# Four graph layers in one launch: normalized tiles scaled on ScalarE, weights prepared between the first graph's steps, and a new written-out order

### What is the reference?

```python
def _layernorm(x): return (x - m) / jnp.sqrt(v + eps)     # over the 128 features
h = jnp.maximum(_layernorm(x), 0.0); x = x + attention_8_heads(h, adj)     # layer 0
h = jnp.maximum(_layernorm(x), 0.0); x = x + gated_attention(h, adj)       # layer 1
h = jnp.maximum(_layernorm(x), 0.0); x = x + five_gru_steps(h, adj)        # layer 2
h = jnp.maximum(_layernorm(x), 0.0); x = x + conv_and_messages_gru(h)      # layer 3
```

### What does the change do?

The scale step of the normalization moves from DVE to ACT, as hN = x * rstd + shift with shift = -mean * rstd; DVE writes -mean beside the variance, POOL multiplies it by rstd. The preparation is taken apart: loads, products and splits become steps of a strand `weights`, which stand between the steps of graph 0 (and do nothing for the others), each with its own semaphore, and graph 0's input is loaded second. Weight arrays get other staging buffers. `START` and `TURN` are new throughout; the distance between graphs in `START` is 130.310 instead of 130.324. On PE, turn 0 of graph g now stands after the first of the four `weighted` steps of layer 1 of g-1 instead of after all four, and `qk` and `keys` stand before `transpose_out` of g-2. On DVE the last residual addition of g-2 (L1048) now stands after `norm_stats` of turn 2 of g-1.

```diff
-START = (0.000, 130.324, 260.647, 390.971, 521.295, 651.618, 781.942, 912.266, 1042.589,
+START = (0.000, 130.311, 260.611, 390.929, 521.241, 651.553, 781.863, 912.173, 1042.483,
...
+            def inputs(s):
                 load(xin[s][:, :, :], nodes(x, s), loaded["xin"][s])
...
+            load(cols[:, :], cols_d, cols_loaded)
+            inputs(0)
+            load(PT[0][:, 0:2, :].rearrange("p t n -> p (t n)"), fcw, fc_loaded)
+            load(PT[1][:, 0:2, :].rearrange("p t n -> p (t n)"), fpw, fc_loaded)
+            masks(0)
+            load(raw, wraw[:, 0:WALL - WRAW], raw_loaded)
+            load(xin[1][:, 0:2, :].rearrange("p t n -> p (t n)"), wraw[:, WALL - WRAW:WALL - WRAW + 2 * DIM], raw_loaded)
+            load(pre, prew, pre_loaded)
+            load(adjT[1][:, :, :], c2w[:, 0:TILES * NODES].rearrange("p (t n) -> p t n", t=TILES), c2_loaded)
+            load(xin[1][:, 2, :], c2w[:, TILES * NODES:TAPS * DIM], c2_loaded)
+            masks(1)
+            sp.wait_ge(asym_banked, 1)
+            sp.wait_ge(c2_low, 1)
+            inputs(1)
...
                 pool.tensor_tensor(rstd[s][:, :], var[s][:, :], mhalf[:, :], ALU.pow).then_inc(OS["rstd"][s], 1)
+                pool.wait_ge(*own("rstd", g, turn))
+                pool.wait_ge(*own("negm", g, turn))
+                pool.tensor_tensor(shift[s][:, :], negm[s][:, :], rstd[s][:, :], ALU.mult).then_inc(OS["shift"][s], 1)
...
-            pe.wait_ge(w_loaded, 7 * 16)
...
+            def weights(g):
+                yield
+                if g > 0:
+                    return
+                pe.wait_ge(fc_loaded, 2 * 16)
+                pe.wait_ge(setup_dve, 2)
+                for h in range(HEADS):
+                    pe.matmul(B[1][:, 2, 2 * h:2 * h + 2], fcT[:, part(h)], cols[:, CI["qw"]:CI["qw"] + 2])
...
+                yield
+                for h in range(HEADS):
+                    last = pe.matmul(B[1][:, h // 4, (h % 4) * DIM:(h % 4 + 1) * DIM], fcT[:, part(h)], fp[:, part(h)])
+                last.then_inc(m_banked, 1)
+                yield
...
+                pe.matmul(B[1][:, 3, 0:DIM], col("fpb").broadcast_to([P, P]), ident[:, :], start=False, stop=True)\
+                    .then_inc(m_banked, 1)
+                yield
...
+                for layer in range(4):
+                    pe.matmul(B[1][:, layer, 0:3 * DIM], pre[:, part(layer)], pre[:, LAYERS2 * DIM:(LAYERS2 + 3) * DIM])
...
-            in_order("PE", values, keys, heads, layer1, layer2, layer3, taps)
+            in_order("PE", weights, values, keys, heads, layer1, layer2, layer3, taps)
...
-            act.activation(WH[:, 0:WFIRST], stage[0], ACT.Copy).then_inc(w_split, 1)
-            act.activation(WH[:, WFIRST:WALL], stage[1][:, 0:WALL - WFIRST], ACT.Copy).then_inc(w_split, 1)
...
+                act.activation(WH[:, WFIRST:WRAW].rearrange("p (t n) -> p t n", t=2), B[1][:, 0:2, :], ACT.Copy).then_inc(m_high, 1)
+                yield
+                act.wait_ge(raw_ready, 1)
+                act.activation(WH[:, WRAW:WALL], raw, ACT.Copy).then_inc(raw_high, 1)
...
+            def norm_scale(g, turn, src):
+                s = g % SLOTS
+                act.wait_ge(*own("shift", g, turn))
+                for t in range(TILES):
+                    act.activation(hN[s][:, part(t)], src[s][:, t, :], ACT.Identity, bias=shift[s][:, t:t + 1],
+                                   scale=rstd[s][:, t:t + 1]).then_inc(OS["normed"][s], 1)
...
+                dve.tensor_scalar(negm[s][:, :], mv[s][:, :, 0], -1.0, None, ALU.mult).then_inc(OS["negm"][s], 1)
-
-            def norm_scale(g, turn, src):
-                s = g % SLOTS
-                dve.wait_ge(*own("rstd", g, turn))
-                for t in range(TILES):
-                    dve.tensor_scalar(hN[s][:, part(t)], src[s][:, t, :], mv[s][:, t, 0:1], rstd[s][:, t:t + 1],
-                                      ALU.subtract, ALU.mult).then_inc(OS["normed"][s], 1)
```

More of the change, by code:

```diff
@@ L132 @@
[L132 to L138, removed]
@@ L139 @@
-    ("DVE", "tile_copies"): (69.711, 73.710, 76.987, 82.999, 90.021, 94.522, 100.644, 108.178, 115.018, 117.672,
[9 rows of a table removed]
+    ("SP", "transfers"): (195.755, 205.259, 230.869, 257.509, 332.748, 389.403),
+    ("Pool", "inputs"): (114.763, 119.967, 196.110),
+    ("Pool", "normalized"): (164.743, 164.743, 164.743, 165.522, 165.522, 165.522, 166.327, 172.948, 173.877,
[25 rows of a table added]
+    ("Activation", "values"): (129.881, 142.823, 149.092, 162.250, 167.823, 168.346),
+    ("Activation", "weights"): (136.446, 144.317, 171.621, 171.621, 183.143),
@@ new lines @@
+    ("Activation", "softmax"): (161.958, 161.958, 161.958, 164.540, 167.064, 167.967, 171.501, 171.501, 171.501,
[5 rows of a table added]
+    ("Activation", "tile_copies"): (180.283, 183.007, 188.144, 191.734, 199.587, 202.991, 210.210, 213.096, 223.245,
[9 rows of a table added]
+    ("DVE", "values"): (101.192, 147.024, 153.676, 164.343, 165.760, 174.299, 175.420, 198.301),
+    ("DVE", "weights"): (116.034, 132.369, 147.753, 148.158, 150.066, 165.154, 180.186, 190.142, 210.474),
+    ("DVE", "softmax"): (160.521, 160.521, 162.191, 162.191, 170.012, 173.556, 178.281, 178.281, 179.596, 180.126,
+        180.331, 180.888, 194.333, 195.211, 196.001, 196.867, 203.113, 203.113, 204.035, 204.262, 206.394, 208.771,
+        208.776, 211.088, 213.746, 214.895, 217.377, 223.003, 232.917, 236.481, 238.370, 238.722),
@@ L231, in build @@
         var = [sb(f"var{s}", [P, TILES]) for s in SL]
+        negm = [sb(f"negm{s}", [P, TILES]) for s in SL]
+        shift = [sb(f"shift{s}", [P, TILES]) for s in SL]
         rstd = [sb(f"rstd{s}", [P, TILES]) for s in SL]
@@ L469, in W @@
                 return WH[:, a:a + n], WLO[:, a:a + n]
-            pe.wait_ge(w_loaded, 7 * 16)
-            fcT = PT[0][:, 0:2, :].rearrange("p t n -> p (t n)")
-            fp = PT[1][:, 0:2, :].rearrange("p t n -> p (t n)")
-            for h in range(HEADS):
-                pe.matmul(B[0][:, h // 4, (h % 4) * DIM:(h % 4 + 1) * DIM], fcT[:, part(h)], fp[:, part(h)])
-            for h in range(HEADS):
-                pe.matmul(B[0][:, 2, 2 * h:2 * h + 2], fcT[:, part(h)], cols[:, CI["qw"]:CI["qw"] + 2])
@@ L480, in _ @@
-            pe.wait_ge(setup_dve, 2)
-            pe.matmul(B[0][:, 3, 0:HEADS], dcol("qkw").broadcast_to([P, P]), cols[:, 0:HEADS])
-            for h in range(HEADS):
-                pe.matmul(B[1][:, 0, 0:DIM], cols[:, h:h + 1].broadcast_to([P, P]), fp[:, part(h)], start=(h == 0), stop=False)
-            pe.wait_ge(ident_ready, 2)
-            pe.matmul(B[1][:, 0, 0:DIM], col("fpb").broadcast_to([P, P]), ident[:, :], start=False, stop=True)
-            pre = PT[0][:, 2:4, :].rearrange("p t n -> p (t n)")
@@ L531, in values @@
                         pe.wait_ge(*own("residual", g - SLOTS, 3))
+                    if i == 0 and g == 0:
+                        pe.wait_ge(m_low, 1)
                     if i == 2:
@@ L684, in layer2 @@
                     yield
+                    if turn == 0:
+                        pe.wait_ge(wi_low, 1)
                     pe.wait_ge(*after("agg_high", turn))
@@ L841, in layer1 @@
                 yield
+                norm_scale(g, 1, X)
+                yield
                 h_high(g, 1)
@@ L944, in layer3 @@
                 cand_act(g, cell, "bih3n")
-            in_order("Activation", values, softmax, tile_copies, layer1, layer2, layer3)
+            in_order("Activation", weights, values, softmax, tile_copies, layer1, layer2, layer3)
         @block.vector
@@ L997, in _, with weights @@
-            dve.tensor_tensor(d2("sh1", 2), c2("b1", 2), d2("t1", 2), ALU.subtract)
-            dve.wait_ge(setup_act, 1)
-            dve.tensor_tensor(VQL[:, :], VQ[:, :], VQH[:, :].bitcast(F32), ALU.subtract).then_inc(setup_dve, 1)
-            dve.wait_ge(w_split, 3)
-            dve.tensor_tensor(WLO[:, WFIRST:WALL], stage[1][:, 0:WALL - WFIRST],
-                              WH[:, WFIRST:WALL].bitcast(F32), ALU.subtract).then_inc(w_split, 1)
+            def weights(g):
+                yield
+                if g > 0:
+                    return
+                dve.wait_ge(vq_banked, 1)
+                vq = B[1][:, 2, 0:2 * HEADS].rearrange("p (h a) -> p a h", a=2)
+                dve.tensor_scalar(CQ[:, 0:HEADS], B[1][:, 3, 0:HEADS], d2("tq"), None, ALU.add)
+                dve.tensor_copy(VQ[:, 0:HEADS], vq[:, 0, :])
+                dve.tensor_scalar(VQ[:, HEADS:2 * HEADS], vq[:, 1, :], -1.0, None, ALU.mult).then_inc(vq_ready, 1)
+                yield
+                dve.wait_ge(vq_ready, 1)
+                dve.wait_ge(vq_high, 1)
+                dve.tensor_tensor(VQL[:, :], VQ[:, :], VQH[:, :].bitcast(F32), ALU.subtract).then_inc(vq_low, 1)
+                yield
+                dve.wait_ge(m_high, 1)
+                dve.tensor_tensor(WLO[:, WFIRST:WRAW].rearrange("p (t n) -> p t n", t=2), B[1][:, 0:2, :],
```

(31 more changed lines are left out.)

159 lines of the change are left out of this document (91 added, 68 removed), and 94 rows, old and new, of the table TURN.

### Where does the old version spend its time?

The page is one execution under the profiler, slowest core; times in us unless marked ns, Lnnn a source line. Parts: engine busy times, 40 slices in busy tenths (PEclk is TensorE's granted clock), DMA queues, the critical chain, the costliest instruction groups (busy, mean ns, idle before and its releaser), DMA issues. The chain is left out here.

```text
span 2306.5 us, 36323 instructions
## 1 busy us (share of the span) xinstructions
PE 2122.3 (92%) x12626; PEld 1787.2 (77%) x12626; DVE 1666.9 (72%) x4784; ACT 1506.2 (65%) x2964; POOL 794.1 (34%) x888
## 2 busy tenths in 40 slices
PE   3889999998999999899998999999899999999966
PEld 3769788796978878787786978879697887868744
DVE  3668686877868787786867868687786868778643
ACT  1949485684948668395775939577494866849532
POOL 0333334342343434334243333333333343423311
PEclk7989999999999999999999999999999999999988
DMA  3010001010010101001010000101001010100100
GB/s 117 28 38 13 30 24 37 29 38 28 1 37 28 38 28 37 24 6 38 28 38 28 20 26 21 38 29 38 28 1 42 24 37 28 38 10 1 38 5 5
DMA packets 46791, 65.73 MB, mean 28 GB/s; under 512 B 3728, under 2 KB 21392, under 8 KB 46352
## 3 DMA queue, kind: packets, MB, share of 16 engines
q1 hardware_dynamic: 46608, 63.41, 8.4%
HBM read 59.21 MB, written 4.19 MB: 27 GB/s over the span
## 5 line engine op out<-in xcount | busy, mean ns | idle before, releaser
L573 PE MATMUL banks<-F,PT 128*128 128x128 f32 x4096 | 545.1, 276 | 3.5 <-ACT PT L834 2.8
L573 PEld LDWEIGHTS banks<-F,PT 128*128 128x128 f32 x4096 | 505.4, 192 | 27.6 <-issue 11.7
L1114 DVE COPY PT<-banks 128x512 f32<-128x512 f32 x256 | 176.1, 688 | 156.6 <-PE banks L567 156.1
L869 ACT ACTIVATE F<-banks,dcols 128x512 f32<-128x512 f32 x288 | 193.3, 682 | 27.1 <-PE banks L465 23.3
L431 POOL TENSOR_TENSOR HS<-HT,HS 128x512 fp32r<-128x512 f32 x64 | 83.3, 1301 | 366.7 <-ACT HS L898 366.7
L834 ACT ACTIVATE PT<-banks 128x512 f32<-128x512 f32 x256 | 150.4, 587 | 75.5 <-PE banks L567 75.2
L368 POOL TENSOR_TENSOR rstd<-var,mhalf 128x4 f32<-128x4 f32 x64 | 79.7, 1245 | 324.3 <-DVE var L1017 324.3
L398 POOL TENSOR_SCALAR tiles<-tiles,rden 128x512 f32<-128x512 f32 x192 | 131.9, 696 | 172.4 <-DVE rden L1104 172.2
L398 POOL TENSOR_SCALAR U<-U,rden 128x512 f32<-128x512 f32 x192 | 137.6, 729 | 134.7 <-DVE rden L1104 134.7
L461 PE MATMUL banks<-HS,WH 128*128 128x512 f32 (+1 forms) x368 | 165.2, 449 | 1.6 <-ACT HS L797 1.4
L398 POOL TENSOR_SCALAR adjT<-adjT,rden 128x512 f32<-128x512 f32 x128 | 93.8, 736 | 202.2 <-DVE rden L1104 202.2
(11 more groups left out here) (208 smaller groups left out, 5488.9 us busy)
## 6 DMA issues: line engine op xcount, KB each, us to landing
adjN<-in_adj_dram SPq DMA_DIRECT2D x32, 1024.0 KB, 5.2
adjT<-in_adjt_dram SPq DMA_DIRECT2D x16, 1024.0 KB, 5.4
xin<-in_x_dram SPq DMA_DIRECT2D x18, 256.0 KB, 2.8
out_dram<-X SPq DMA_DIRECT2D x16, 256.0 KB, 2.3
F<-in_c2w_dram SPq DMA_DIRECT2D x1, 1088.0 KB, 9.0
F<-in_wraw_dram SPq DMA_DIRECT2D x1, 1076.0 KB, 9.8
PT<-in_fcw_dram SPq DMA_DIRECT2D x1, 512.0 KB, 3.8
PT<-in_fpw_dram SPq DMA_DIRECT2D x1, 512.0 KB, 5.2
```

Source lines behind the costliest of these rows:

```text
L573: last = pe.matmul(B[s][:, 3, part(j)], PT[s][:, k, part(j)], G[s][:, k, h * DIM:(h + 1) * DIM], start=(h == 0 and j == 0 and k == 0), sto ...
L869: act.activation(F[s][:, tile, :], B[s][:, bank, :], func, bias=dcol(bias), scale=0.5)\
L1114: dve.tensor_copy(PT[s][:, j, :], pt_bank(s, j)).then_inc(S["pt_dve"], 1)
```

### How long did it take before?

| | |
|---|---|
| median of 3 runs | 2305.72 us (2302.09 to 2308.01) |
| the profiled execution | 2308.35 us |
| its span in the profile | 2306.5 us |
| PE busy | 2122.3 us, 92% |
| DVE, ACT, POOL busy | 72%, 65%, 34% |
| mean granted clock of PE | 0.95 of 2.4 GHz |

### Faster or slower?

Change in run time: -4.7%.

The kernel after takes 2196.94 us (median of 4 runs, 2194.28 to 2198.59), the kernel before beside it 2304.93 (2302.09 to 2308.01): ratio 0.953, 95% interval 0.951 to 0.955.

The account below looks back on a forecast made before the run. PE was taken to set the 136.5 us period, with waits followed by low clock. Period -3.1 times 15 = -47, start -27, tail +1: -73, so 2233 us; own range 2208 to 2258, over the cases 2193 to 2294.

Parts of the forecast that it names:

- The start: Before the periods: late weights prepared between graph 0's steps, first keys near 23.4 us; -27 us, bounds -33 and -15.
- Turn 1: PE's 2.1 us wait for DVE's scale step beside POOL's `weights3`, and 1.4 of low clock, go: -3.5 us a period.
- Turn 0: `weighted` steps cover the splits; `qk` and value 1 wait, low clock stays: -1.4 us a period, bounds -3.5 and +1.5.
- New waits: ACT's 16 added instructions a graph make three PE inputs later, at turn 3 and in layer 2: +1.8 us a period.
- The sum: Whole kernel: -3.1 us a period, times 15 = -47; with -27 for the start and +1 for the tail, -73.
- The tail: At the end, where one graph is alone, two scale steps are each 0.5 us longer: +1 us.
- (2): Rival: at turn 0 too the clock holds, -3.5, and new waits are 1; period -6, 2190 us; chance 0.09.
- (3): Rival: the scale step is simply longer on ACT at all four turns; period +2, 2310 us; chance 0.06.
- (1): Rival: turn 1's wait goes but turn 0 lengthens by 1.7, so the period stays; 2280 us; chance 0.22.
- (4): Rival: ACT, full in the heads, does layer 2's instructions one softmax step later; period +3.4, 2331 us; chance 0.06.
- (5): Rival: ACT holds graph 0 until all splits are done, start gives only 8 us, period as forecast; 2252 us; chance 0.07.

Follow-up runs that it names:

- e5: The kernel after with all weight-preparation steps due at once, ahead of graph 0, the loads in the new order: 2211.62 us.
- e4: The kernel before with one wait added on POOL, holding its weights3 products until DVE has finished the next graph's turn-1 scale step: 2238.22 us.
- e3: The kernel before with the scale step of turn 1 alone on ACT, the other three turns on DVE: 2240.95 us.
- e1: The kernel after with the scale step back on DVE at all four turns, no shift and no -mean: 2256.68 us.
- e10: The kernel after with turn 0 in the order of the kernel before on PE, ACT and DVE: 2199.05 us.
- e2: The kernel before, order and start unchanged, with the scale step on ACT at all four turns: 2256.41 us.
- e6: The kernel after with the scale step of turn 2 alone on DVE, behind the residual of g-2: 2194.95 us.
- e11: The kernel after with POOL's gate addition on DVE, residual ahead of gate update, last result's transpose between `qk` and `keys`, turn 2's scale on DVE: 2201.16 us.
- e12: e11 with the turn-0 transpose behind all `weighted` steps, `h_low` and QK behind the gate dots, and the residual behind the statistics: 2182.73 us.
- e8: The kernel after with POOL's 128x512 gate addition moved to DVE behind QK, and a subtraction also put behind QK: 2206.98 us.

### Why was the prediction right, and what was mis-sized?

**The start**, -27: it came out at -25.1, in part by luck. The first keys are at 20.32 (forecast 23.4), 36.65 us gained and not 33.6; e5 prices what the late pieces give back at 5.3 (forecast 6.6). Another 6.3 (271.00 against 281.82 is 10.8 for 17.1 earlier keys) are lost in graph 0's own way through the new order. I had not seen these; which step loses them was not tried. So 3.0 us more gain at the keys and 5.0 more given back nearly cancel.

**Turn 1**, -3.5: right mechanism, shown by e4 (POOL moved away), e3 (DVE's step moved away) and e1 (put back), but -4.2 in size. I added the idle times, 2.1 us. The four transposes in pieces, however, lasted from 1074.12 to 1077.52, 3.40 us, against 0.60 in one block in e4 (0.78 after), so some 2.8 hang on it; with the 1.4 of the low clock that is 4.2. The 1.4, like the 1.8 at turn 0, was taken from a whole stretch of 4 us, though PE was busy only 3.31 (2.95) of it. On the busy time it is 1.2 there, and 0.2 more in the next 4 us, where the clock was still at 0.94; at turn 0 it is 1.3 in that stretch. The scale step on ACT took 1.65 and not 1.35, the shift 0.20 and not 0.25, and the half microsecond of wait that I left standing did not come.

The straight line between two ACT rows was too low. The Trainium skill, "ScalarE: Activation LUTs", section "What ACT_TABLE_LOAD costs", gives for a pointer bias 280 ns and 0.833 ns per element, 93 more for a pointer scale, and an overlap of 93: an estimate of 480 ns for one and 1.64 us for four. The trace agrees: 480 to 483 ns and 1.65 us.

**Turn 0**, -1.4: -1.9, and the step that failed is its reason. The `weighted` steps behind the transpose did cover the splits, and `qk` and value 1 waited (1.0 and 0.8 us) as written; but e10 undoes that order at no loss. Two other things shortened the stretch.

First, 0.5 of the 1.9 came with turn 1. e4 and e3 have turn 0 in the order of before, with much the same waits of PE, and a is 16.82 and 16.95 in them, not 17.38. The clock held longer there: in e4, in the place of the first line of the earlier trace rows, PE is busy the same 2.95 us, at 0.72 instead of 0.56.

```profile
935.25:939.25 4.00, 2.95 (x17) 2.89 (x18) 3.64 (x17) 0.30 (x1) 0.00 (x0) 0.72 0.21 66
```

Second, the remaining 1.4 came with the new tables, as far as PE's waits show by an earlier last cell above all, which I had ruled out ("the cell's end does not move against the `weighted` steps"): it ended 5.2 us behind the start of `weighted`, and now 4.4 (DVE's last step of it from 900.09 to 900.78). I did not foresee the wait for QK (1.34) behind a gate dot that POOL slows; and the low clock stayed, as forecast.

**New waits**, +1.8: the term that was most wrong. The middle stretch is 0.5 longer, and no wait for ACT is among PE's largest. In the old order all but turn 1 on ACT cost +0.6 in a and +0.6 in b (e2 against e3). In the new tables turn 2 costs nothing (e6). At turn 3 a part of the price is left: PE's four transposes, fed tile by tile from ACT, take 0.91 us instead of 0.60, in the mean of eleven periods. The remaining 0.2 of the middle stretch is busy time of PE, at a clock of 1.00. I estimated this term from the old order's rows without asking which steps the new order puts in front.

**The sum**: -4.22 - 1.94 + 0.50 = -5.66 in these periods, and -5.9 over all 14 distances (one of them, 1827.90 to 1954.42, is 126.52), against -3.1. **The tail** is 3 us shorter and not 1 longer; its cause was not tried.

**The rivals.** (2) forecast this period, -6, but by the clock holding at turn 0, which it does not (0.66): its number came and its mechanism did not. (3) is that the step is simply longer on ACT. The Trainium skill, "Perfetto Trace Analysis", section "Optimizing Scalar/DVE Operations", says that an operation is faster on DVE where DVE has a performance mode for it. The rows agree where DVE is undisturbed: e2 is 15 us slower than e3, in the old order. It is not seen at turn 2 of the new order (e6, no change), and is turned round at turn 1. (1), (4) and (5) did not come.

### What carries over to other kernels?

Where an instruction takes four times as long at one place as at another, look first at what runs beside it: moving the neighbour (e4, two lines) gave 67 of the 108 us, without touching the instruction. Moving the step to another engine paid here only at the place where the collision is, and what it cost elsewhere depended on the order written around it. Where two paths end together, shortening one of them gives nothing (e6, e11); look for both, and shorten both (e12). A wait that is taken away can also come back, and longer, at the next operand (e8).

### What did the runs show of the hardware?

Two kinds of DVE instructions, both with all their operands in SBUF, take as long as the two-input POOL instruction of 128x512 beside them: the scale step of 128x128 1.25 us instead of 0.28 (4.99 and 1.12 for four), and a gate dot 1.35 instead of 0.28 beside an addition of 1.41. A DVE instruction that reads a PSUM bank was not slowed: the masked scores of L1125 in the kernel before took 0.68 us both in the 31 cases that began beside such a POOL instruction and in the 31 that had none beside them. ACT's scale step is the same with POOL at work (1.65) and without (1.64, the turn-0 step at 1005.49). The Trainium skill, "SBUF — State Buffer", section "SBUF: two separate sides", says that a DVE instruction in a mode with two ports, or with two inputs from SBUF, and a GpSimd instruction take a shared pair of ports in turn, each for a whole instruction; these rows agree, above all that every DVE tile of the scale step waits about one POOL product.
